# Softmax weights read from PSUM in three attention passes of a four-layer graph network

### Which function is being tuned?

```python
# layer 0; layer 1 is the same with a = leaky_relu(a_src[src] + a_dst[dst])
a = (kw * q_e).sum(-1) * pri / sqrt_d
amax = jax.ops.segment_max(a, dst, num_segments=n)
ex = jnp.exp(a - amax[dst])
denom = jax.ops.segment_sum(ex, dst, num_segments=n)
agg = jax.ops.segment_sum(msg * (ex / denom[dst])[..., None], dst, num_segments=n)
# layer 3
s = jnp.exp(jnp.clip(score, -5.0, 5.0))[:, :, None]
wV = jax.ops.segment_sum(V[src] * s, dst, num_segments=N)
z = jax.ops.segment_sum(s, dst, num_segments=N)
```

### Which lines change?

In the three attention passes ScalarE computes the exponentials a second time, into a PSUM bank (in the softmax passes for a span of four visits at once, into one bank; in the clipped pass for each visit, into two banks in turn). VectorE multiplies the values by that copy. The copy in `wv` stays, for the sum. To have a bank free in the softmax passes, the turned logits, the turned-back maxima and the spread maxima share one bank, so that TensorE turns a span's logits only after VectorE has read the spread maxima of the span before.

```diff
-        ps_turn, ps_top = p.ps("ps_turn", [P, 512]), p.ps("ps_top", [P, 512])
+        ps_top, ps_weight = p.ps("ps_top", [P, 512]), p.ps("ps_weight", [P, 512])
...
+        turned_top = ps_top[:, 0:P]
+        part9 = ps_top[:, P:P + 9 * SG].rearrange("p (n k) -> p n k", k=9)
+        ref8 = ps_top[:, 288:288 + 8 * SG].rearrange("p (n k) -> p n k", k=8)
...
                     if known(w, 1):
                         pe.wait_ge(ends_done, w)
-                    nc.tensor.transpose(ps_turn[:, 0:P], logit[:, r, :], c["ident"]).then_inc(turn_done, 1)
+                        pe.wait_ge(gap_b, w)
+                    nc.tensor.transpose(turned_top, logit[:, r, :], c["ident"]).then_inc(turn_done, 1)
...
                 def block_max(w, r):
                     pe.wait_ge(marked, w + 1)
                     pe.wait_ge(ends_low, w + 1)
-                    if known(w, 1):
-                        pe.wait_ge(gap_b, w)
...
                     if s % SPAN == 0:
                         act.wait_ge(gap_done, t * 3 + s // SPAN + 1)
+                        if known(u, 1):
+                            act.wait_ge(wv_done, u)
+                        nc.scalar.activation(ps_weight[:, 0:SH], gap[:, s // SPAN, :], ACT.Exp).then_inc(span_weighed, 1)
...
-                    nc.vector.tensor_tensor(wv4[:, s % 4, :, :, 0:hd], vals, bcast(wv4[:, s % 4, :, :, hd], [P, G, heads, hd]),
-                                            ALU.mult).then_inc(wv_done, 1)
+                    j = s % SPAN
+                    weights = ps_weight[:, j * GH:(j + 1) * GH].rearrange("p (g h) -> p g h", g=G)
+                    nc.vector.tensor_tensor(wv4[:, j, :, :, 0:hd], vals, bcast(weights, [P, G, heads, hd]), ALU.mult).then_inc(wv_done, 1)
...
+        ps_weight = [p.ps(f"ps_weight{j}", [P, 512]) for j in range(2)]
...
                         act.wait_ge(gap_done, u + 1)
+                        if known(u, 2):
+                            act.wait_ge(wv_done, u - 1)
+                        nc.scalar.activation(ps_weight[s % 2][:, 0:G * heads], gap[:, s % 3], ACT.Exp).then_inc(gap_weighed, 1)
...
-                                            bcast(wv4[:, w, :, :, hd], [P, G, heads, hd]), ALU.mult).then_inc(wv_done, 1)
+                                            bcast(ps_weight[s % 2][:, 0:G * heads].rearrange("p (g h) -> p g h", g=G), [P, G, heads, hd]),
+                                            ALU.mult).then_inc(wv_done, 1)
```

More of the change, by code:

```diff
@@ L508, in softmax_pass @@
         ps_hist = p.ps("ps_hist", [P, 512]) if hist is not None else None
-        part9 = ps_top[:, 0:9 * SG].rearrange("p (n k) -> p n k", k=9)
-        ref8 = ps_top[:, 160:160 + 8 * SG].rearrange("p (n k) -> p n k", k=8)
+        turned_top = ps_top[:, 0:P]
+        part9 = ps_top[:, P:P + 9 * SG].rearrange("p (n k) -> p n k", k=9)
+        ref8 = ps_top[:, 288:288 + 8 * SG].rearrange("p (n k) -> p n k", k=8)
         feat_in, flag_in = ([p.sem(f"{n}{j}") for j in range(3)] for n in ("feat_in", "flag_in"))
@@ L517, in softmax_pass @@
          tops_a, tops_b, risen, carried, drop_done, top_high, top_low, ref_done, gap_a, gap_b, gap_done, rectified, fade_done,
-         weight_done, wv_done, faded, sum_done, acc_done, kept_done, hot_done, hist_done, hist_read) = (p.sem(n) for n in (
+         span_weighed, weight_done, wv_done, faded, sum_done, acc_done, kept_done, hot_done, hist_done, hist_read) = (p.sem(n) for n in (
              "slot_free", "zeroed", "squares_done", "pick_t_done", "pick_tb_done", "pick_b_done", "pick_done", "q_done",
@@ L521, in softmax_pass @@
              "ends_low", "marked", "restarted", "top_part", "absent_done", "tops_a", "tops_b", "risen", "carried", "drop_done",
-             "top_high", "top_low", "ref_done", "gap_a", "gap_b", "gap_done", "rectified", "fade_done", "weight_done",
+             "top_high", "top_low", "ref_done", "gap_a", "gap_b", "gap_done", "rectified", "fade_done", "span_weighed", "weight_done",
              "wv_done", "faded", "sum_done", "acc_done", "kept_done", "hot_done", "hist_done", "hist_read"))
@@ L547, in turn_logits @@
                         pe.wait_ge(ends_done, w)
-                    nc.tensor.transpose(ps_turn[:, 0:P], logit[:, r, :], c["ident"]).then_inc(turn_done, 1)
+                        pe.wait_ge(gap_b, w)
+                    nc.tensor.transpose(turned_top, logit[:, r, :], c["ident"]).then_inc(turn_done, 1)
                 def turn_back(w, r):
                     pe.wait_ge(run_done, w + 1)
-                    nc.tensor.transpose(ps_turn[:, P:2 * P], run[:], c["ident"]).then_inc(back_done, 1)
+                    nc.tensor.transpose(turned_top, run[:], c["ident"]).then_inc(back_done, 1)
                 def block_max(w, r):
@@ L800, in scan_tiles @@
                     dve.wait_ge(turn_done, w + 1)
-                    nc.vector.tensor_tensor_scan(run[0:SH, :], flag_r[:, r, :], ps_turn[0:SH, 0:P], -BIG, ALU.add, ALU.max).then_inc(run_done, 1)
+                    nc.vector.tensor_tensor_scan(run[0:SH, :], flag_r[:, r, :], turned_top[0:SH, :], -BIG, ALU.add, ALU.max).then_inc(run_done, 1)
                 def pick_ends(w, r):
                     dve.wait_ge(back_done, w + 1)
-                    nc.vector.tensor_tensor(ends[:], ps_turn[:, P:P + SH].rearrange("p (n h) -> p n h", h=heads),
+                    nc.vector.tensor_tensor(ends[:], turned_top[:, 0:SH].rearrange("p (n h) -> p n h", h=heads),
                                             bcast(res["last"][:, bass.ds(w * SG, SG)], [P, SG, heads]), ALU.mult).then_inc(ends_done, 1)
@@ L1036, in clipped_pass @@
         rows_ready, slot_free = p.sem("rows_ready"), p.sem("slot_free")
-        squares_done, pick_t_done, pick_done, q_done, prod_done, logit_done, gap_done, weight_done, wv_done, sum_done, acc_done = (
-            p.sem(n) for n in ("squares_done", "pick_t_done", "pick_done", "q_done", "prod_done", "logit_done", "gap_done",
+        squares_done, pick_t_done, pick_done, q_done, prod_done, logit_done, gap_done, gap_weighed, weight_done, wv_done, sum_done, acc_done = (
+            p.sem(n) for n in ("squares_done", "pick_t_done", "pick_done", "q_done", "prod_done", "logit_done", "gap_done", "gap_weighed",
                                "weight_done", "wv_done", "sum_done", "acc_done"))
```

### What did one profiled run look like?

How to read it: one execution, slowest core, us unless ns; L and a number is a source line. 1 busy time by engine, 2 the same in 40 slices (tenths; PEclk the granted TensorE clock), 3 DMA queues, 4 the chain that set the end, 5 groups by cost and what they waited for, 6 DMA issues and landing times. The chain is left out here.

```text
span 12267.4 us, 163836 instructions
## 1 busy us (share of the span) xinstructions
PE 7009.8 (57%) x42251; PEld 5729.3 (47%) x42252; DVE 4629.4 (38%) x12320; ACT 2861.6 (23%) x7408; POOL 6243.9 (51%) x6484
## 2 busy tenths in 40 slices
PE   5766667666662555555556233333335667666667
PEld 3555555555561444444444222322223555555555
DVE  3144444444445444444444611111112333333334
ACT  1233333333331333333333200000001122222212
POOL 1244554454542555555555066666663555555552
PEclk9866665666665555555555655555655666666667
DMA  3322222222211111111111111111112222222221
GB/s 117 133 69 69 71 72 69 70 71 68 71 55 32 38 39 39 37 39 38 38 39 38 26 48 46 47 47 46 47 46 54 80 78 79 77 79 77 78 77 50
DMA packets 378191, 733.63 MB, mean 60 GB/s; under 512 B 168714, under 2 KB 218689, under 8 KB 371430
## 3 DMA queue, kind: packets, MB, share of 16 engines
q0 software_dynamic: 251264, 621.88, 18.3%
q1 hardware_dynamic: 99322, 100.13, 2.5%
q10 hardware_dynamic: 27500, 10.39, 0.3%
HBM read 655.07 MB, written 76.88 MB: 60 GB/s over the span
## 5 line engine op out<-in xcount | busy, mean ns | idle before, releaser
L461 POOL DMA_INDIRECT edges_rows<-kv_typed,edges_idx_r x1568 | 1509.8, 963 | 1521.3 <-DVE edges_wv L781 1041.6
L461 POOL DMA_INDIRECT edges_rows<-gat_rows,edges_idx_r x1568 | 1519.0, 969 | 1414.1 <-DVE edges_wv L781 930.6
L461 POOL DMA_INDIRECT edges_rows<-kv_rows,edges_idx_r x1568 | 1515.4, 966 | 1166.8 <-DVE edges_wv L1145 707.3
L461 POOL DMA_INDIRECT edges_rows<-conv_rows,edges_idx_r x1568 | 1538.4, 981 | 790.9 <-issue 431.9
L609 PE MATMUL edges_ps_sum<-edges_wv,edges_pick 128*128 128x132 f32 x7040 | 1718.3, 415 | 61.0 <-issue 55.7
L985 PE MATMUL edges_ps_sum<-edges_rows,edges_pick 128*128 x3520 | 756.7, 353 | 1573.9 <-issue 1395.2
L609 PEld LDWEIGHTS edges_ps_sum<-edges_wv,edges_pick 128*128 128x128 f32 x7040 | 1455.7, 301 | 228.6 <-issue 206.7
L985 PEld LDWEIGHTS edges_ps_sum<-edges_rows,edges_pick 128*128 128x128 f32 x3520 | 643.2, 256 | 1687.4 <-issue 1686.2
L1083 PE MATMUL edges_ps_q<-q,edges_pick_t 128*128 x3520 | 770.5, 390 | 921.5 <-ACT edges_pick_t L1121 700.5
L1083 PEld LDWEIGHTS edges_ps_q<-q,edges_pick_t 128*128 128x128 f32 x3520 | 701.7, 295 | 971.3 <-issue 970.6
L591 PE MATMUL edges_ps_q<-q,edges_pick_t 128*128 x3520 | 821.0, 408 | 545.1 <-ACT edges_pick_t L696 344.2
(11 more groups left out here) (328 smaller groups left out, 11272.9 us busy)
## 6 DMA issues: line engine op xcount, KB each, us to landing
kv_typed<-l0pre_out SPq DMA_DIRECT2D x49, 1024.0 KB
edges_rows<-kv_typed,edges_idx_r POOLq DMA_INDIRECT x1568
edges_rows<-gat_rows,edges_idx_r POOLq DMA_INDIRECT x1568
edges_rows<-conv_rows,edges_idx_r POOLq DMA_INDIRECT x1568
edges_rows<-kv_rows,edges_idx_r POOLq DMA_INDIRECT x1568
edges_feat_r<-visit_features ACTq DMA_DIRECT2D x660, 10.0 KB
x<-in_x SPq DMA_DIRECT2D x2, 3136.0 KB
kv_rows<-l3pre_kv SPq DMA_DIRECT2D x7, 896.0 KB, 4.1
```

The costliest lines, as they stand in the source:

```text
L461: pool.indirect_dma_start(rows[:, k, g * width:(g + 1) * width], None, table, bass.IndirectOffsetOnAxis(ap=idx_r[:, k, g:g + 1], axis=0)). ...
```

### What were the times without the change?

| what | value |
|---|---|
| median of 3 runs | 12297.95 us |
| profiled execution, its own time | 12269.33 us |
| its span | 12267.4 us |
| TensorE matmuls busy | 7009.8 us (57%) |
| TensorE weight loads busy | 5729.3 us (47%) |
| VectorE busy | 4629.4 us (38%) |
| ScalarE busy | 2861.6 us (23%) |
| GpSimd busy | 6243.9 us (51%) |
| granted TensorE clock, mean | 0.607 of full speed |

### What was predicted before the run?

It took the loop between the engines as the bound, neither GpSimd's gather queue nor VectorE by itself. Its terms: 12298 - 15 + 40 + 10, about 12330 us; it predicted 12325, 8 times in 10 between 12190 and 12440.

### Faster or slower?

The kernel now needs 0.82% more time.

The changed kernel takes 12379.67 us, the median of 10 runs (12344.01 to 12390.5), beside 12275.83 us for the kernel before, run with it. The ratio is 1.0082, 95% interval 1.0068 to 1.0095: slower by about 100 us.

What follows compares the result with a forecast made beforehand.

Steps and rivals of the forecast that it cites:

- a change of under half a per cent: Whole kernel: time within 0.5% of the kernel before, chance 0.49.
- the case of a loss over half a per cent: Whole kernel: slower by over 0.5%, chance 0.29.
- the added exponential: ScalarE, three attention passes: all in line about 167 us; ahead of the one-hot TensorE sometimes awaits, a quarter counted, 40 us.
- the merged bank: Softmax passes: TensorE waits for the gap subtraction before turning the next span; at most some 75 us, 10 us counted.
- The weighing's own time stays: VectorE's weighing multiply: 687 ns with an SBUF pair, 688 for an equal-sized multiply that reads PSUM.
- A gather beside the two-input weighing: GpSimd gathers: 1.12 us in place of 0.95 beside the SBUF pair; if contention, it goes, 60 us in three passes.
- The gathers that no longer wait: GpSimd, three passes: of 60 us shorter gathers, much falls where the queue waits for a slot anyway; 15 us gain counted.
- The way to the other side: Three passes: gathers 60 us sooner, all counting as freed slots come earlier too, exponentials hidden; 12235 us.

### Why was the prediction wrong?

The main cause, by the runs: the change took away the second SBUF input of VectorE's weighing, and that input was worth time to the kernel. With both inputs in SBUF the weighing held back the GpSimd gathers that began beside it; without, they run freely, and the pass gets longer. Replacing the weighing of the clipped pass by an instruction of equal length with one SBUF input and no PSUM input (the weights are left out), nothing else changed, made the kernel slower by 0.42% (0.32 to 0.52), 44 us between the medians; the clipped pass's change alone made it slower by 0.55% (0.42 to 0.68), 64 us. With the same copy of the weights in SBUF in place of PSUM the difference was 0.07% (-0.05 to 0.20).

That the time is lost by way of the gathers is inferred, not shown: the hold-up is the one direct effect of the second input that the traces show, and in the clipped pass it comes and goes with the loss in every kernel without a pause, but no run took the hold-ups away and kept both inputs in SBUF.

Point by point:

- The forecast was 12325 us (its terms add up to 12333), 27 us over the 12298 of the kernel before, with a change of under half a per cent as the likeliest case. It took 12379.67 us, ratio 1.0082 (1.0068 to 1.0095), 104 us between the medians. The range, 12190 to 12440 us, held it; the case of a loss over half a per cent had been given 0.29. That the forecast pointed to the slower side was luck: it came from two costs, the added exponential and the merged bank, that the runs don't find.
- The weighing's own time stays. Right: 687 ns before, 682 after, in the softmax passes.
- A gather beside the two-input weighing takes 1.12 us in place of 0.95, and if that is contention, it goes. Right. In the clipped pass of before, 157 of the 1568 gathers began while a weighing ran and took 1155 ns on average, the others 945; after, 177 began so and took 946 (counted from the starts and lengths in the two traces). The size was right too: 60 us less of gathers was forecast for three passes, and 25.6, 7.5 and 33.0 us were measured.
- The gathers that no longer wait gain 15 us. This is the step that failed. The gathers of the clipped pass did get 33 us shorter, but GpSimd's wait for the weighing to free slots grew from 707.3 to 794.1 us. The term has the wrong sign: not 15 us gained in three passes but 44 to 64 us lost in one.
- The added exponential stands ahead of the one-hot and costs 40 us, a quarter of its time. Not so. With one, two or three exponentials for each visit of the clipped pass the kernel was slower by 0.59, 0.55 and 0.63%; with two, but the copy unread, by 0.08% (-0.03 to 0.19). For the clipped pass, which has two thirds of the added time, that is 13 us between the medians and nothing that is clear of noise.
- The merged bank costs 10 us. It costs nothing measurable: alone it gave 1.0002 (0.9992 to 1.0013).
- The way to the other side, 60 us gained because freed slots come earlier, rested on the same belief that an engine's shorter work can't cost time.

What is left of the whole, 0.82% less 0.55%, is about 35 us in the two softmax passes, and its cause is open. By the traces the first of them grew by 10 us, from 3031.1 to 3041.1; but in six traces of other kernels that leave this pass as it was, it took 3008.6 to 3047.0 us, so that is within the spread. The second grew from 2933.1 to 2958.9 us, and there the same six traces gave 2931.9 to 2941.1. That the second pass lost its time in the same way is argued only: its gathers got shorter by just 5 ns, 969 to 964, and no run changed the softmax passes alone with the weights in PSUM. ScalarE's new waits are too short to be the reason, 20.5 us idle ahead of the span's exponentials in both passes together:

```profile
L650 ACT ACTIVATE edges_ps_weight<-edges_gap 128x64 f32<-128x64 f32 x220 | 52.3, 238 | 20.5 <-DVE edges_gap L876 11.6 <-issue 4.8
```

How an undisturbed gather costs time is open. The traces give a hint: in the clipped pass before, TensorE's semaphore updates come at 0.26 per us while gather packets move (pauses under 0.6 us counted as moving) and at 0.80 outside. The hold-ups parted the stream: pauses of 0.6 to 1 us between packets came 142 times before, and 7 times with the clipped pass changed or with the one-input weighing. Against it stands the pause: 0.43 us of idle work put ahead of each group of gathers was followed by a count of such pauses of 350 in the kernel before and 234 in the one with the clipped pass changed; it gave some 0.4% to both, and left 0.51% between them (1.0015 against 0.9964). The changed kernel with 234 such pauses was still no faster than the kernel before with 142. So how often the stream pauses doesn't account for the loss. Nor do the standstills, in which TensorE, VectorE and ScalarE are all idle for over 2 us (matmul ends are modelled): in the clipped pass they add up to 532 us before and to 495 with the one-input weighing. That the hold-ups come just when VectorE is at work may be what counts, and no run tests that.

The granted clock isn't the cause either. It was 0.64 in the clipped pass before and 0.62 after, which looks like one; but with the unread copy it was 0.62 too, in a pass of 2663.2 us, as this view of busy time by stretch shows. Its columns are the stretch, its length, busy us and instructions of TensorE's matmuls, its weight loads, VectorE, ScalarE and GpSimd, then clock, DMA share and GB/s. First the kernel before, then that with the unread copy, then the changed one:

```profile
9454.90:12109.80 2654.90, 1740.50 (x8958) 1454.45 (x8956) 953.96 (x2129) 529.39 (x1283) 1515.40 (x1568) 0.64 0.27 79
```

```profile
9474.00:12137.20 2663.20, 1782.81 (x8957) 1486.85 (x8956) 954.14 (x2129) 578.51 (x1709) 1518.34 (x1568) 0.62 0.28 78
```

```profile
9495.90:12202.10 2706.20, 1813.33 (x8977) 1511.56 (x8977) 952.42 (x2132) 579.97 (x1713) 1482.32 (x1568) 0.62 0.26 77
```

### What carries over to other kernels?

Where one engine sends gathers far ahead and then waits for the others to free its slots, don't book a shorter gather as a gain: look first at whether the engine's idle time grows by what its busy time lost, and by more. Here 33 us less of gathers came with 87 us more of waiting. Before giving a price to an added instruction on an engine that is idle most of the time, ask what waits for that engine in a row of its own; here three exponentials cost no more than one. And when a change moves an operand, test the place of the operand alone, with all its writes and waits kept: the kernel with the copy in SBUF, slower by 0.07% and not 0.55, ruled out the added exponential, the writing of the copy and ScalarE's new wait at once.

### What did the runs show of the hardware?

A VectorE instruction with two SBUF inputs holds back an indirect DMA that GpSimd issues while it runs: in the clipped pass of the kernel before 1155 ns on average in place of 945, up to 1460, and in its two softmax passes 1172 ns (114 gathers) and 1182 ns (77). A gather that had begun first was not slowed by the weighing (219 of them in the clipped pass, 945 ns), and neither was the weighing (686 ns, with 681 and 679 where no gather is held). With one input in PSUM, or one input in all, the gather isn't held back (946 and 948 ns). The Trainium skill, SBUF — State Buffer, "Who interferes with whom", says that a VectorE instruction with two SBUF inputs contends with a GpSimd instruction that reads SBUF, and that one with at most one SBUF input, outside certain modes, doesn't; the gather reads its row numbers from SBUF (`edges_idx_r`), and the traces agree, at 1155 and 945 ns. The same section of the Trainium skill says of a probe that a `tensor_tensor` did not stall a DMA in it, and infers that this is so because the writing of descriptors needs the write interface; here the gather's own instruction was held up beside a `tensor_tensor`, and the measurement decides.

A pause made the kernel faster: a memset of 0.43 us on GpSimd ahead of each group of gathers of the clipped pass, 168 us of added work, gave 0.36% (0.22 to 0.50) to the kernel before. Its cause wasn't looked for beyond the two runs.
